# Attention streams: weighting first in VectorE's step, one-hot products in two halves at the head of TensorE's step

### What is the reference?

```python
# layer 2: graph attention, 4 heads of 32 features
h = jnp.einsum('ni,hio->nho', x, W)
e = e_src[src] + e_dst[dst]
e = jnp.where(e >= 0, e, 0.2 * e)
e_max = jnp.maximum(jax.ops.segment_max(e, dst, num_segments=n), 0.0)
exp_e = jnp.exp(e - e_max[dst])
alpha = exp_e / (jax.ops.segment_sum(exp_e, dst, num_segments=n)[dst] + 1e-10)
out = jax.ops.segment_sum(alpha[..., None] * h[src], dst, num_segments=n)

# layer 3: the same softmax, over other logits and values
e_att = nodes[senders] @ Ws + bs + edges @ We + be
recv = (nodes @ Wr + br)[receivers]
logits = mish(e_att + recv) @ attn_w + attn_b      # per head
out = segment_sum(softmax_by_receiver(logits) * e_att)
```

### What does the change do?

- VectorE's step begins with the weighting of group n, then come the edge scores (layer 2) or edge sums (layer 3), and only then the additions of the windows of group n-1.
- TensorE's step begins with the one-hot products, in two halves of four tiles. Each half waits for the additions of the same half of the group before, and counts `win_ok` up by one of its own; VectorE's additions wait for one half at a time.
- `msg` has two buffers, so the weighting waits for the products of two groups ago.
- The last softmax stage writes into `total` instead of a tile `alpha` of its own, so the wait for `alpha_ps` moves ahead to operation 13; the places `g.lr` are kept in BF16. Both make room for the second buffer.

```diff
--- before.py
+++ after.py
@@ -1287,11 +1287,11 @@
 
         V = [sb(f"V{i}", [P, GT * W]) for i in range(SLOTS)]
         idx, rel, hotT = two("idx", [P, GT], I32), two("rel", [P, GE], BF16), two("hotT", [P, 2, GE])
-        msg, hot, lr = sb("msg", [P, GE]), two("hot", [P, GE]), two("lr", [P, GT])
+        msg, hot, lr = two("msg", [P, GE]), two("hot", [P, GE]), two("lr", [P, GT])
         scores = two("scores", [P, 2, CR, HEADS])
         masks, row_masks = sb("masks", [SR, 8, ROW], BF16), sb("row_masks", [HEADS, 4, CR])
         RESET_S, RESET_L, PRE_NEG, SUF_NEG, KEEP_S, KEEP_L, PRE, SUF = (masks[:, m, :] for m in range(8))
-        both, w, total, alpha = sb("both", [SR, 2, ROW]), sb("w", [SR, ROW]), sb("total", [SR, ROW]), sb("alpha", [SR, ROW])
+        both, w, total = sb("both", [SR, 2, ROW]), sb("w", [SR, ROW]), sb("total", [SR, ROW])
         spread, picked, carry = sb("spread", [SR, 2, CR]), sb("picked", [SR, 2, CR + 1]), sb("carry", [SR, 2])
         top, den = two("top", [HEADS, 2 * (CR + 1)]), two("den", [HEADS, 2 * (CR + 1)])
         small = sb("small", [HEADS, 6])
@@ -1393,7 +1393,7 @@
                         wait_pos(eng, away_ok, t.n - 1)
                         eng.copy(lr[t.pair][:, :], g.lr[:, bass.ds(t.n * GT, GT)]).then_inc(lr_ok, 1)
                         eng.wait_ge(lr_ok, t.n + 1)
-                        wait_pos(eng, win_ok, t.n - 1)
+                        wait_pos(eng, win_ok, 2 * (t.n - 1))
                         for k in range(GT):
                             ins = eng.activation(hot[t.pair][:, P * k:P * k + P], g.iota_row[:, :], ACT.Square, bias=lr[t.pair][:, k:k + 1], scale=-1.0)
                         ins.then_inc(away_ok, 1)
@@ -1430,6 +1430,17 @@
                     eng.matmul(aw_ps, g.ones_row[:, :], aw[:, 0:HD], start=True, stop=True).then_inc(aw_ok, 1)
 
                 def step(p):
+                    if (t := p.group(mix)) is not None:
+                        before = p.group(mix + 1)
+                        eng.wait_ge(msg_ok, t.n + 1)
+                        eng.wait_ge(hot_ok, t.n + 1)
+                        for half in range(2):
+                            if before is not None:
+                                eng.wait_ge(added, adds_through(before) - GT // 2 * (1 - half))
+                            for k in range(GT // 2 * half, GT // 2 * (half + 1)):
+                                ins = eng.matmul(win[:, P * k:P * k + P], msg[t.pair][:, P * k:P * k + P], hot[t.pair][:, P * k:P * k + P],
+                                                 start=True, stop=True)
+                            ins.then_inc(win_ok, 1)
                     if layer == 2 and (t := p.group(1)) is not None:
                         block0 = load_ints(nc, PE, g.block0, t.n, NB - 1)
                         eng.wait_ge(hotT_ok, 2 * t.n + 2)
@@ -1467,15 +1478,6 @@
 
                         eng.wait_ge(soft_ok, SOFT_OPS * k.c + 17)
                         eng.matmul(ends, hsel[:, :], spread[:, :, :].rearrange("s a q -> s (a q)"), start=True, stop=True).then_inc(ends_ps, 1)
-                    if (t := p.group(mix)) is not None:
-                        eng.wait_ge(msg_ok, t.n + 1)
-                        eng.wait_ge(hot_ok, t.n + 1)
-                        if (before := p.group(mix + 1)) is not None:
-                            eng.wait_ge(added, adds_through(before))
-                        for k in range(GT):
-                            ins = eng.matmul(win[:, P * k:P * k + P], msg[:, P * k:P * k + P], hot[t.pair][:, P * k:P * k + P],
-                                             start=True, stop=True)
-                        ins.then_inc(win_ok, 1)
                     if (k := p.chunk(soft)) is not None:
 
                         eng.wait_ge(soft_ok, SOFT_OPS * k.c + 3)
@@ -1490,7 +1492,7 @@
                         eng.wait_ge(soft_ok, SOFT_OPS * k.c + 32)
                         pairs = weights_ps[:, k.side].rearrange("p (q j) h -> p j q h", j=2)
                         for j in range(2):
-                            ins = eng.transpose(pairs[:, j], alpha[:, P * j:P * j + P], g.ident[0:SR, 0:SR])
+                            ins = eng.transpose(pairs[:, j], total[:, P * j:P * j + P], g.ident[0:SR, 0:SR])
                         ins.then_inc(alpha_ps, 1)
                 over_ring(eng, step, mix)
 
@@ -1531,8 +1533,9 @@
                             for sums in (g.acc, acc_b):
                                 cols = bass.ds(rank0[0], 1)
                                 eng.tensor_tensor(sums[:, cols], sums[:, cols], scale_ps, ALU.mult).then_inc(added, 1)
-                        eng.wait_ge(win_ok, t.n + 1)
                         for k in range(GT):
+                            if k % (GT // 2) == 0:
+                                eng.wait_ge(win_ok, 2 * t.n + 1 + k // (GT // 2))
                             sums, cols = (g.acc, acc_b)[k % 2], bass.ds(rank0[k], P)
                             wait_pos(eng, added, so_far + k - 1)
                             eng.tensor_tensor(sums[:, cols], sums[:, cols], win[:, P * k:P * k + P], ALU.add).then_inc(added, 1)
@@ -1578,9 +1581,9 @@
                 def weigh(p):
                     if (t := p.group(mix)) is not None:
                         eng.wait_ge(alpha_ps, t.chunk + 1)
-                        wait_pos(eng, win_ok, t.n)
+                        wait_pos(eng, win_ok, 2 * (t.n - 1))
                         values = V[t.slot][:, :].rearrange("p (k w) -> p k w", w=W)[:, :, 0:F].rearrange("p k (h f) -> p k h f", h=HEADS)
-                        eng.tensor_tensor(msg[:, :].rearrange("p (k h f) -> p k h f", k=GT, h=HEADS), values,
+                        eng.tensor_tensor(msg[t.pair][:, :].rearrange("p (k h f) -> p k h f", k=GT, h=HEADS), values,
                                           bcast(weights_ps[:, t.side, GT * t.j:GT * t.j + GT, :], 3, HD), ALU.mult).then_inc(msg_ok, 1)
 
                 def places(p):
@@ -1637,6 +1640,7 @@
                     soft_op(k, 11, eng.scalar_tensor_tensor(both[:, 0, :], PRE_NEG, carry[:, 0:1], both[:, 0, :], ALU.add, ALU.max))
                     soft_op(k, 12, eng.scalar_tensor_tensor(both[:, 1, :], SUF_NEG, carry[:, 1:2], both[:, 1, :], ALU.add, ALU.max))
                     done(k, 12)
+                    wait_pos(eng, alpha_ps, k.c)
                     soft_op(k, 13, eng.scalar_tensor_tensor(total[:, :], both[:, 0, :], floor, both[:, 1, :], ALU.max, ALU.max))
                     done(k, 13)
                     soft_op(k, 14, eng.tensor_tensor(w[:, :], logits, total[:, :], ALU.subtract))
@@ -1676,15 +1680,16 @@
                     done(k, 30)
                     soft_op(k, 31, eng.reciprocal(total[:, :], total[:, :]))
                     done(k, 31)
-                    wait_pos(eng, alpha_ps, k.c)
-                    soft_op(k, 32, eng.tensor_tensor(alpha[:, :], w[:, :], total[:, :], ALU.mult))
+                    soft_op(k, 32, eng.tensor_tensor(total[:, :], w[:, :], total[:, :], ALU.mult))
 
                 def step(p):
-                    add_windows(p)
+                    weigh(p)
                     if layer == 2:
                         edge_scores(p)
                     else:
                         edge_sums(p)
+                    add_windows(p)
+                    if layer == 3:
                         edge_logits(p)
                     if (k := p.chunk(soft + 1)) is not None:
                         chain_max(k)
@@ -1692,7 +1697,6 @@
                         run_sum(k)
                     if (k := p.chunk(soft + 3)) is not None:
                         share(k)
-                    weigh(p)
                     places(p)
                     if (k := p.chunk(soft)) is not None:
                         run_max(k)
@@ -1712,7 +1716,7 @@
         g.psA, g.psB, g.psC, g.psD = (c.enter_context(nc.psum_tensor(n, [P, 1024], F32)) for n in ("psA", "psB", "psC", "psD"))
         g.iota_row, g.iota_col, g.iota_col2 = sb("iota_row", [P, P]), sb("iota_col", [P, 1]), sb("iota_col2", [P, 1])
         g.ident, g.ones_row = sb("ident", [P, P]), sb("ones_row", [1, P])
-        g.lr, g.rank0, g.block0 = sb("lr", [P, NT]), sb("rank0", [1, NT], I32), sb("block0", [1, NT], I32)
+        g.lr, g.rank0, g.block0 = sb("lr", [P, NT], BF16), sb("rank0", [1, NT], I32), sb("block0", [1, NT], I32)
         g.node, g.ranked, g.last_edge, g.has_edge = sb("node", [P, NB], I32), sb("ranked", [P, NB]), sb("last_edge", [P, NB], I32), sb("has_edge", [P, NB])
         with ExitStack() as early:
             sb1 = lambda n, s, t=F32: early.enter_context(nc.sbuf_tensor(n, s, t))
```

### Where does the old version spend its time?

The page is one execution under the profiler, slowest core; times in us unless marked ns, Lnnn a source line. Parts: engine busy times, 40 slices in busy tenths (PEclk is TensorE's granted clock), DMA queues, the critical chain, the costliest instruction groups (busy, mean ns, idle before and its releaser), DMA issues. The chain is left out here.

```text
span 6149.7 us, 89108 instructions
## 1 busy us (share of the span) xinstructions
PE 4215.2 (69%) x22663; PEld 3451.4 (56%) x22664; DVE 4103.9 (67%) x7351; ACT 2916.0 (47%) x4702; POOL 3942.3 (64%) x3442
## 2 busy tenths in 40 slices
PE   5146666665688888888837489988844777777762
PEld 4123333334566666666625489988834676776651
DVE  9369999995455555555534156555555788888875
ACT  0068888882244444444411033333321676777761
POOL 0367777774388888888840777777704766666633
PEclk5578999896688888888855555556566888888875
DMA  0186666763255555555533233333302433333321
GB/s 10 23 247 216 215 215 215 219 215 97 78 92 92 92 93 96 92 92 95 92 68 84 74 85 85 86 90 86 76 15 77 130 112 108 110 109 109 110 57 42
DMA packets 562705, 660.62 MB, mean 107 GB/s; under 512 B 132735, under 2 KB 411296, under 8 KB 562336
## 3 DMA queue, kind: packets, MB, share of 16 engines
q1 hardware_dynamic: 325090, 394.91, 20.9%
q0 software_dynamic: 197568, 223.52, 19.9%
q10 hardware_dynamic: 39776, 38.80, 2.1%
HBM read 519.55 MB, written 137.37 MB: 107 GB/s over the span
## 5 line engine op out<-in xcount | busy, mean ns | idle before, releaser
L1195 POOL DMA_INDIRECT sums<-fs_total_b,fs_to_b x392 | 617.7, 1576 | 119.9 <-issue 97.6
L1195 POOL DMA_INDIRECT sums<-fs_total_a,fs_to_a x392 | 612.2, 1562 | 119.6 <-issue 92.7
L1377 POOL DMA_INDIRECT at_V<-table,at_idx_a x392 | 411.8, 1051 | 200.6 <-issue 109.1
L1538 DVE TENSOR_TENSOR acc<-acc,psA 128x128 f32 x784 | 226.3, 289 | 467.9 <-PE psA L1476 448.5
L467 POOL DMA_INDIRECT G_a<-in_x,idx_a x392 | 406.4, 1037 | 203.9 <-issue 129.4
L1377 POOL DMA_INDIRECT at_V<-table,at_idx_b x392 | 407.3, 1039 | 200.2 <-issue 141.9
L467 POOL DMA_INDIRECT G_b<-in_x,idx_b x392 | 414.5, 1057 | 123.7 <-issue 123.7
L1377 POOL DMA_INDIRECT at_V<-table_heads,at_idx_a x392 | 386.3, 986 | 119.4 <-issue 118.8
L1377 POOL DMA_INDIRECT at_V<-table_heads,at_idx_b x392 | 384.6, 981 | 119.4 <-issue 117.3
L1476 PE MATMUL psA<-at_hot_a,at_msg 128*128 128x128 f32 x1568 | 335.6, 401 | 164.0 <-DVE at_msg L1583 163.6
L1155 DVE TENSOR_TENSOR fs_away<-fs_away,fs_first 128x8 f32<-128x8 f32 x98 | 16.4, 167 | 604.4 <-DMA sums<-fs_total_a,fs_to_a 302.6
(11 more groups left out here) (436 smaller groups left out, 12406.1 us busy)
## 6 DMA issues: line engine op xcount, KB each, us to landing
dist_a<-in_ew SPq DMA_DIRECT2D x49, 512.0 KB
dist_b<-in_ew SPq DMA_DIRECT2D x49, 512.0 KB
ef_a<-in_ef SPq DMA_DIRECT2D x49, 512.0 KB
ef_b<-in_ef SPq DMA_DIRECT2D x49, 512.0 KB
rows<-rows_sb_a SPq DMA_DIRECT2D x49, 512.0 KB
rows<-rows_sb_b SPq DMA_DIRECT2D x49, 512.0 KB
fs_row_a<-in_src SPq DMA_DIRECT2D x49, 512.0 KB
fs_row_b<-in_src SPq DMA_DIRECT2D x49, 512.0 KB
```

Source lines behind the costliest of these rows:

```text
L1195: pool.indirect_dma_start(d["sums"][k % NA], bass.IndirectOffsetOnAxis(ap=to[t.slot][:, k:k + 1], axis=0), total[t.slot][:, P * k:P * k + ...
L1377: pool.indirect_dma_start(V[t.slot][:, k * W:(k + 1) * W], None, table, bass.IndirectOffsetOnAxis(ap=idx[t.pair][:, k:k + 1], axis=0)).the ...
L1538: eng.tensor_tensor(sums[:, cols], sums[:, cols], win[:, P * k:P * k + P], ALU.add).then_inc(added, 1)
```

### How long did it take before?

| | |
|---|---|
| time, median of 3 (lowest, highest) | 6147.08 us (6146.49, 6150.6) |
| profiled execution: its own time, its span | 6151.53 us, 6149.7 us |
| busy over the span: PE, DVE, ACT, POOL | 69%, 67%, 47%, 64% |
| attention layer 2, steady stretch | inside 3600 to 4400 us |
| the same: PE, DVE, ACT, POOL busy in 4000 to 4200 us; granted clock | 180.1, 121.0, 72.9, 152.5 us; 0.59 |
| attention layer 3, steady stretch | inside 4900 to 5900 us |
| the same: PE, DVE, ACT, POOL busy in 5200 to 5400 us; granted clock | 148.0, 166.6, 140.6, 132.8 us; 0.83 |

### Did it help?

The kernel now needs 2.3% more time.

The changed kernel took 6288.77 us (median of 4 runs, 6279.66 to 6296.04) against 6148.4 us for the kernel before: a ratio of 1.0227, 95% interval 1.021 to 1.0245, about 140 us slower. The forecast was 6320 us, with 6110 to 6420 around it.

What follows compares the result with a forecast made beforehand. The prediction took a new VectorE-TensorE loop to bound both layers, instead of GpSimd in layer 2 and VectorE in layer 3: +215 us in layer 2 and -40 in layer 3 sum to +175, so 6320 us, range 6110 to 6420.

Steps and rivals of the forecast that it cites:

- closes a loop: Both layers: score or edge-sum addition waits for previous-step TensorE products, these follow one-hot products, which wait for window additions following that addition.
- Layer 2 was GpSimd's at 10.26 us a step: Layer 2 before the change: GpSimd's gathers set the step, 78 groups of 10.26 us in 800 us; TensorE nearly as full.
- A step of 12.5 us in layer 2: Layer 2 after the change: plain step of 10.8 us plus 1.7 us average for chunk steps, against GpSimd's 10.26 us.
- the four surcharges: Layer 2's four chunk steps of seven: +3.5, +4.1, +2.7 and +1.9 us for small products and VectorE work coming last.
- The plain step's sum: Layer 2: 9.2 us of TensorE products + 0.4 + 0.9 + latencies of about 0.3 = 10.8 us.
- 215 us for layer 2: Layer 2's total loss: 12.5 - 10.26 = 2.2 us a step, times 98 groups, +215 us.
- Layer 3: the old wait goes, the loop takes its place, -40 us: Layer 3: VectorE's wait for one-hot products goes, worth at most 137 us; the loop replaces it, net -40 us.
- +45 at the granted clock of before: Layer 3: loop of 13.3 us a step with chunk steps, against 12.8 before, +45 us.
- -90 at the full clock: Layer 3: loop of 11.9 us a step with TensorE at its full clock, -90 us.
- The other side, 6055 us if TensorE ran at the higher clock in both loops: Strongest way to a faster kernel: layer 2 stays at 10.26 us, layer 3 gives 90 us; faster had chance 0.25.

### Why was the prediction right?

It held that the change closes a loop through VectorE and TensorE, that layer 2 would pay for it and layer 3 gain a little, and gave 6320 us. Measured were 6289 us; layer 2 was slower, layer 3 faster, by 158 and 39 us where 215 and 40 had been forecast. The mechanism of layer 2 is right and its size too large; in layer 3 the exchange of one wait for another is right, and that the size fits is in good part luck.

**The main cause.** With the one-hot products back behind TensorE's receiver products and all else as changed, the kernel took 5961 us instead of 6289: the head position on TensorE costs 328 us under VectorE's new order. At the head they wait for the window additions, and everything behind them waits too: receiver products, then the small chunk products. VectorE's new order makes that worse, since it puts the additions behind the score or edge-sum addition, which itself waits for the previous step's receiver products. With the window additions put back ahead of those, weighting still first, the kernel took 6163 us, 126 us less. The two orders condition each other: with the products behind, VectorE's whole new order, weighting first and additions behind the scores, did not cost but gained 116 us (6077 us with both orders back, 5961 with TensorE's alone). The 126 and the 116 us are not prices of one and the same move: TensorE's new head under VectorE's whole old order was not run.

**Layer 2 was GpSimd's at 10.26 us a step.** Right: 78 groups passed in 800 us with gathers waiting for next to nothing but issue, and with TensorE's order back it ran at 10.4 us again, TensorE 91% busy (726 of 800 us). TensorE's work alone did not set that pace, nor did its clock: before the change 37 of 78 groups of receiver products took over 6.5 us, in steps of 10.3 us all the same. That is also why the old wait of VectorE for one-hot products there, 218 us of 800, could be taken away without a shorter step.

**A step of 12.5 us in layer 2.** Right in sum: 12.4 us over 56 groups. The parts are nearly right too, if they are timed where the loop closes, from one score addition to the next: the three plain steps of a chunk's seven took 10.3 us on average, where 10.8 had been forecast, and the four chunk steps 14.0, where 10.8 and the mean of the four surcharges make 13.9. Inside, errors partly offset each other. The plain step's sum had the receiver products at their mean of 5.5 us; they took 3.7 to 4.1 us in most plain steps, which then took 9.6 to 10.1 us, and 6.83 us at the lower clock level in the others, which took 12.7 to 13.2. And one member was missing in the chunk steps: ScalarE builds the next one-hots only after the chunk's exponential, and TensorE's head waited for them 86.4 us of 1000 (43.2 for each of two buffers), 7.2 us each time; the third chunk step took 15.2 us, where 13.5 had been put. Moving the chunk products ahead of the receiver scores in layer 2 gave 77 us back, half of what layer 2 had lost.

**215 us for layer 2.** The mis-sized term: it was 158 us. The surplus of a step, forecast as 2.2 us and measured as 2.13 (12.43 against 10.30), was multiplied by 98, but only the 84 steps with gathers pay it. The last six steps, which have neither gathers nor receiver products, are 6.7 us apart before and 3.3 us after, so the end of the layer gained 20 us: 84 steps times 2.13 us less 20 us is 159 us.

**Layer 3: the old wait goes, the loop takes its place, -40 us.** The exchange is right: the 109 us of waiting for one-hot products in 1000 became 114 us of waiting for chunk products and edge sums. The size is luck, though it was -39 us. The forecast chose -40 between +45 at the granted clock of before and -90 at the full clock, and spread it over all 98 steps, 0.4 us each; the clock rose from 0.84 to 0.88 over a stretch of 1000 us. The steady steps gained only 0.12 us each (12.80 to 12.68 us), 10 us over 84 of them; 20 of the 39 us are the layer's last six steps, as in layer 2, which the forecast had not looked at, and the rest lies at the layer's two ends.

**The other side, 6055 us if TensorE ran at the higher clock in both loops.** It did not come in layer 2: the mean granted clock stayed at 0.59, with 25 of 80 groups' receiver products at 6.83 us (granted clock 0.50 throughout) and the others at 3.7 to 4.1 us (0.88 to 0.96). The Trainium skill, in "TensorE: Matmul & The Clock Gate", section "Part 1: The HAM clock gate (the "warmup" mystery)", says that the clock has two states only, half and full. The trace agrees: a step's one-hot products took 3.78 us where the granted clock was 0.50 and 2.08 us where it was 1.00, in layer 3 after, and the means of longer stretches lie between.

**What was not foreseen** is that the parts are good. Halves, buffers, the shared tile and the BF16 places with both old orders took 6077 us, 76 us faster than before; with VectorE's new order too, 5961 us, 3.1% faster than before. The change lost by one of its moves, the place of the one-hot products.

### What carries over to other kernels?

Before moving work to the head of an engine's step, write down what it waits for, and whether that waiter's own input comes from the work now behind it; then add up the loop, and compare it with what bounds the step today. A small product on which another engine's next stage hangs is a candidate for a place ahead of the wide work, and the price of its place shows in the waits of that stage: here the move cut VectorE's chunk waits from 193 to 39 us of 800 and raised its wait for the wide products from 115 to 216, for 77 us less in all. The Trainium skill, "Trainium Architecture — The Big Picture", section "Inside one NeuronCore", says that engines have instruction streams of their own and meet only through semaphores; this case shows the other side of it, that within a stream a wait at the head, 7.19 us for ScalarE here, holds back products that need nothing of it.

### What did the runs show that was not expected?

- Reading the eight ranks into VectorE's registers costs 0.9 us of exposed time when only 0.2 us operations stand ahead of it (61.1 us over 68 steps of layer 2), and about nothing behind an operation of 1.2 us (1.1 us over 1000 us in layer 3).
- Taking this 0.9 us away gave 11 us in a layer of 98 steps: half of it came back ahead of the weighting, and TensorE was busy 31 us of 1000 more, since 32 of 81 groups of receiver products ran at the lower clock level where 25 of 80 had.
- Halves, second buffer, shared tile and BF16 places together were worth 70 us in layer 3 with no order changed (1185 to 1115 us); which of them earned it was not run.
- In the loop each group of receiver products at the lower clock level made its step 3 us longer (12.7 against 9.6 us for one and the same step of a chunk), while before the change, with GpSimd's gathers setting the step, 37 of 78 groups were that slow in steps of 10.3 us.
